# Holographic attention stage: 17 distinct frequencies of the real transform packed into two tiles, and the batch loop written out

**Profile.** How to read it: one execution, slowest core, us unless ns; L and a number is a source line. 1 busy time by engine, 2 the same in 40 slices (tenths; PEclk the granted TensorE clock), 3 DMA queues, 4 the chain that set the end, 5 groups by cost and what they waited for, 6 DMA issues and landing times. The chain is left out here.

```text
span 7203.9 us, 120927 instructions
## 1 busy us (share of the span) xinstructions
PE 5395.3 (75%) x33824; PEld 3072.4 (43%) x33825; DVE 4564.6 (63%) x10303; ACT 3538.1 (49%) x6857; POOL 1694.7 (24%) x5167
## 2 busy tenths in 40 slices
PE   6789666896799579987945566666676664799878
PEld 3468355683344234435622233333333332344355
DVE  4433388335688557752288788888888876577531
ACT  1012222121366226651200999999999991266512
POOL 0030200312000000000000676677666760000000
PEclk9889888897899779998967678877777776799989
DMA  0043100232444253431012111111111112534310
GB/s 31 0 137 110 40 0 0 88 114 101 105 75 80 61 151 60 79 64 45 6 43 85 33 34 33 32 34 34 32 32 34 34 26 61 152 63 74 68 40 23
DMA packets 321652, 416.88 MB, mean 58 GB/s; under 512 B 61665, under 2 KB 208482, under 8 KB 321058
## 3 DMA queue, kind: packets, MB, share of 16 engines
q1 hardware_dynamic: 308770, 377.19, 21.9%
q0 software_dynamic: 12288, 33.57, 1.5%
HBM read 257.30 MB, written 152.04 MB: 57 GB/s over the span
## 5 line engine op out<-in xcount | busy, mean ns | idle before, releaser
L2173 ACT ACTIVATE attn_b_heads_signs<-attn_b_heads_scores,attn_b_heads_at_now 128x256 bf16<-128x256 f32 (+6 forms) x1792 | 1465.0, 819 | 68.8 <-POOLq L2314 32.8
L1705 ACT ACTIVATE ffn_heads_pt<-ffn_heads_sct 128x1024 f32<-128x1024 f32 (+3 forms) x768 | 588.5, 810 | 354.7 <-PE ffn_heads_sct L1636 271.3
L2065 PE MATMUL attn_b_heads_sc<-attn_b_heads_ka,attn_b_heads_qa 96*128 96x512 bf16 (+3 forms) x768 | 319.0, 499 | 482.5 <-DVE attn_b_heads_scores L2352 384.9
L1758 DVE TENSOR_REDUCE ffn_heads_nmax<-ffn_heads_sc 128x1 f32<-128x512 f32 (+1 forms) x896 | 585.7, 687 | 148.8 <-PE ffn_heads_sc L1610 81.2
L1607 PE MATMUL ffn_heads_sc<-ffn_heads_ks,ffn_heads_qs 96*128 96x512 bf16 (+3 forms) x1536 | 484.4, 344 | 72.2 <-DMA ffn_heads_v<-v_rows 58.1
L2407 DVE MAX8 attn_b_heads_below<-attn_b_heads_sc 128x8 f32<-128x256 f32 (+6 forms) x448 | 371.3, 833 | 122.1 <-issue 80.0
L2352 DVE TENSOR_SCALAR_CACHE_REDUCE attn_b_heads_scores<-attn_b_heads_sc 128x128 f32<-128x128 f32 (+7 forms) x512 | 373.3, 757 | 84.9 <-PE attn_b_heads_sc L2068 72.2
L1632 PE MATMUL ffn_heads_sct<-ffn_heads_qs,ffn_heads_ks 99*128 99x512 bf16 (+3 forms) x1536 | 409.6, 329 | 8.7 <-ACT ffn_heads_pt L1705 7.8
L2384 DVE TENSOR_SCALAR_CACHE_REDUCE attn_b_heads_above<-attn_b_heads_scores,attn_b_heads_below 128x256 bf16<-128x256 f32 (+6 forms) x448 | 363.2, 873 | 42.2 <-POOL attn_b_heads_below L2291 42.2
L1705 ACT ACTIVATE attn_a_heads_pt<-attn_a_heads_sct 128x1024 f32<-128x1024 f32 (+3 forms) x384 | 297.1, 812 | 162.5 <-PE attn_a_heads_sct L1636 122.5
L2191 ACT ACTIVATE attn_b_heads_pt<-attn_b_heads_sct 128x512 f32<-128x512 f32 x576 | 333.9, 592 | 81.2 <-PE attn_b_heads_sct L2119 80.2
(11 more groups left out here) (430 smaller groups left out, 12619.0 us busy)
## 6 DMA issues: line engine op xcount, KB each, us to landing
qk<-ffn_qkv_part SPq DMA_DIRECT2D x96, 256.0 KB, 2.2
ffn_heads_qs<-qk SPq DMA_DIRECT2D x192, 128.0 KB, 4.3
ffn_heads_ks<-qk SPq DMA_DIRECT2D x192, 128.0 KB, 6.5
ffn_xs<-rows_sorted SPq DMA_DIRECT2D x36, 512.0 KB, 4.2
products_sorted<-ffn_y SPq DMA_DIRECT2D x36, 512.0 KB, 3.2
v_rows<-ffn_qkv_vt SPq DMA_DIRECT2D x8, 2048.0 KB, 8.0
ffn_heads_v<-v_rows SPq DMA_DIRECT2D x32, 512.0 KB, 8.5
qk<-attn_a_qkv_part SPq DMA_DIRECT2D x48, 256.0 KB, 2.2
```

Of the source, the lines that this page charges most:

```text
L1705: nc.scalar.activation(pt[:, j % PT, 2 * p:2 * p + 2, 0:nb * P], sct[:, p, :, 0:nb * P], ACT.Exp).then_inc(pt_full, 1)
L1758: last = nc.vector.tensor_reduce(flat[:, first:second + 1:step], sc[:, bank, 0:len(fill) * w].rearrange("p (n k) -> p n k", k=w), AX.X, AL ...
L2065: last = nc.tensor.matmul(sc[:, n % 2, lo:hi], q[:, t * P:(t + 1) * P], k[:, lo:hi], start=True, stop=not has and not more)
L2173: last = nc.scalar.activation(signs[:, OFF[t] - P:OFF[t + 1] - P], scores[:, h % 4, OFF[t]:OFF[t + 1]], ACT.Sign, bias=at_now[:, h % 4, 0, ...
```

**Starting point.**

| what | value |
|---|---|
| median of 3 runs | 7216.91 us (7216.82 to 7223.69) |
| the profiled execution, its own time | 7205.72 us |
| its span in the trace | 7203.9 us |
| PE busy (share of the span) | 5395.3 us (75%) |
| DVE busy | 4564.6 us (63%) |
| ACT busy | 3538.1 us (49%) |
| mean granted TensorE clock over the span | 0.85 |

**Computes.**

```python
def _L0_attn_a_ref(x, w_qkv, w_out):
    B, S, D, H = (4, 1024, 256, 8)
    HD = D // H
    b, s, d = x.shape
    q, k, v = jnp.split(x @ w_qkv, 3, axis=-1)
    q = q.reshape(b, s, H, HD)      # k and v likewise
...
    fq = jnp.fft.fft(q, axis=-1)
    fk = jnp.fft.fft(k, axis=-1)
    fv = jnp.fft.fft(v, axis=-1)
    kv = jnp.cumsum(fk * fv, axis=1)
    vals = jnp.fft.ifft(kv * jnp.conj(fq), axis=-1).real.astype(x.dtype)
    return vals.reshape(b, s, d) @ w_out
...
x = L0_attn_a_x                                   # (4, 1024, 256) float32
x = x + _L0_attn_a_ref(_layernorm(x, axis=-1), L0_attn_a_w_qkv, L0_attn_a_w_out)
x = x + _L0_ffn_ref(_layernorm(x, axis=-1), ...)
...
```

**Patch.** A real input's spectrum has 17 distinct frequencies of 32, and the first and last are real. 16 real parts (frequencies 0 to 15) of 8 heads make one tile of 128 partitions. The 15 imaginary parts make the other, with frequency 16's real part in the place of frequency 0's zero imaginary part. The rows of those two real frequencies (partitions 0 to 7) need real products instead of complex ones. So ScalarE makes a second copy of the real part, in which those rows hold the other frequency, and a copy of the imaginary part in which they are zero. This is done for q as well as for k. The transform tables grow from 4 to 8 matrices, and each folding product sums over two blocks. Per batch there is one pass of projections, products and scans instead of two, and half the products of the output projection. Results are added to x two tiles at a time.

The batch loop is written out in Python, and the order changes: TensorE transposes the next batch's rows and projects its k between the current batch's q projection and its output projection. q is copied to SBUF, `xrow` holds a whole batch, and k and q have semaphores of their own. The removed lines, which stand in the listing above, are left out here.

```diff
--- before.py
+++ after.py
@@ -224,105 +224,121 @@
+HF = 16
+ZERO = 8
 def holographic(core, wt_dram, wout_dram, dft_dram, *, statistics):
...
     nc = core.nc
...
+    W = 3
     with Stage(core, "holo") as st:
...
+        wt = st.sb("wt", [P, W * DC, D])
         wout = st.sb("wout", [P, DC, D])
...
+        dft = st.sb("dft", [P, 8, P])
+        wf = st.sb("wf", [P, DC, W, 2, P])
+        wg = st.sb("wg", [P, 2, D])
+        inner = st.sb("inner", [P, 1])
+        xrow = st.sb("xrow", [P, TB, D])
         xt = st.sb("xt", [P, DC, S])
...
+        kre, kre2, kim = (st.sb(n, [P, S]) for n in ("kre", "kre2", "kim"))
+        qre, qre2, qim = (st.sb(n, [P, S]) for n in ("qre", "qre2", "qim"))
         t1, t2, t3, t4 = (st.sb(f"t{i}", [P, S]) for i in range(1, 5))
         kvr, kvi = st.sb("kvr", [P, S]), st.sb("kvi", [P, S])
...
+        ar, ai = st.sb("ar", [P, S]), st.sb("ai", [P, S])
         ps = st.ps("ps", [P, 4, 2, 512])
+        inner_full = st.sem("inner_full")
         fold_full, fold_free = st.sem("fold_full"), st.sem("fold_free")
...
+        row_full, tr_full, xt_full = st.sem("row_full"), st.sem("tr_full"), st.sem("xt_full")
+        kp_full, vp_full, qp_full = st.sem("kp_full"), st.sem("vp_full"), st.sem("qp_full")
+        k_full, q_full = st.sem("k_full"), st.sem("q_full")
         v_used, q_used = st.sem("v_used"), st.sem("q_used")
...
+        a_full, y_full, y_used = st.sem("a_full"), st.sem("y_full"), st.sem("y_used")
         loads = []
         loads.append((wt[:], wt_dram.rearrange("(j p) d -> p j d", p=P)))
         loads.append((wout[:], wout_dram.rearrange("(c p) d -> p c d", p=P)))
         loads.append((dft[:], dft_dram.rearrange("a p n -> p a n")))
         statistics(loads)
         block = st.block()
...
+        NF = W * DC
+        HT = TB // 2
+        def slot(i):
+            return ps[:, i, :, :].rearrange("p a n -> p (a n)")
+        @block.gpsimd
+        def _(pool):
+            nc.gpsimd.memset(inner[:], 1.0)
+            pool.drain()
+            nc.gpsimd.memset(inner[0:ZERO, :], 0.0).then_inc(inner_full, 1)
         @block.tensor
         def _(pe):
...
+            for n in range(NF):
+                if n >= 4:
+                    pe.wait_ge(fold_free, n - 3)
+                for part in range(2):
+                    for j in range(DC):
                         last = nc.tensor.matmul(ps[:, n % 4, 0, part * P:part * P + P],
...
+                                                wt[:, n // DC * DC + j, n % DC * P:(n % DC + 1) * P], dft[:, part * DC + j, :],
+                                                start=(j == 0), stop=(j == DC - 1))
+                last.then_inc(fold_full, 1)
+            for part in range(2):
+                pe.wait_ge(fold_free, NF + part - 3)
+                for j in range(DC):
+                    last = nc.tensor.matmul(ps[:, (NF + part) % 4, 0, 0:D], dft[:, 4 + part * DC + j, :], wout[:, j, :],
+                                            start=(j == 0), stop=(j == DC - 1))
+                last.then_inc(fold_full, 1)
+            pe.wait_ge(fold_free, NF + 2)
+            def transposes(b):
                 for t in range(TB):
                     pe.wait_ge(row_full, b * TB + t + 1)
                     for c in range(DC):
...
+                        o = (c * 2 + t % 2) * P
+                        last = nc.tensor.transpose(ps[:, 2 + t // 4, t // 2 % 2, o:o + P],
+                                                   xrow[:, t, c * P:(c + 1) * P], core.ident[:])
                     if t % 2:
                         last.then_inc(tr_full, 1)
...
+            def project(which, part, at, done):
+                for half in range(2):
+                    for d in range(DC):
+                        last = nc.tensor.matmul(ps[:, at, half, :], wf[:, d, which, part, :],
+                                                xt[:, d, half * 512:(half + 1) * 512],
+                                                start=(d == 0), stop=(d == DC - 1))
+                last.then_inc(done, 1)
+            transposes(0)
+            pe.wait_ge(xt_full, HT)
+            for part in range(2):
+                project(1, part, part, kp_full)
+            for part in range(2):
+                project(2, part, 2 + part, vp_full)
+            for b in range(B):
+                pe.wait_ge(k_full, b + 1)
+                for part in range(2):
+                    project(0, part, part, qp_full)
+                if b + 1 < B:
+                    pe.wait_ge(v_used, b + 1)
+                    transposes(b + 1)
+                    pe.wait_ge(xt_full, (b + 2) * HT)
+                    pe.wait_ge(q_full, b + 1)
                     for part in range(2):
...
+                        project(1, part, part, kp_full)
+                pe.wait_ge(a_full, b + 1)
+                for i in range(HT):
+                    for t in range(2):
+                        for part in range(2):
+                            last = nc.tensor.matmul(ps[:, 2 + i // 2, i % 2, t * D:(t + 1) * D],
+                                                    (ar, ai)[part][:, (2 * i + t) * P:(2 * i + t + 1) * P], wg[:, part, :],
+                                                    start=(part == 0), stop=(part == 1))
+                    last.then_inc(y_full, 1)
+                if b + 1 < B:
                     for part in range(2):
...
+                        pe.wait_ge(y_used, b * HT + 2 * part + 2)
+                        project(2, part, 2 + part, vp_full)
         @block.scalar
         def _(act):
@@ -331,65 +347,80 @@
                 nc.scalar.activation(wf[:, n % DC, n // DC, :, :],
                                      ps[:, n % 4, 0, 0:2 * P].rearrange("p (a f) -> p a f", a=2),
                                      ACT.Copy).then_inc(fold_free, 1)
...
+            for part in range(2):
+                act.wait_ge(fold_full, NF + part + 1)
+                nc.scalar.activation(wg[:, part, :], ps[:, (NF + part) % 4, 0, 0:D], ACT.Copy).then_inc(fold_free, 1)
+            def columns(b):
+                for n in range(HT):
+                    act.wait_ge(tr_full, b * HT + n + 1)
                     nc.scalar.activation(xt[:, :, n * 2 * P:(n + 1) * 2 * P],
...
+                                         ps[:, 2 + n // 2, n % 2, :].rearrange("p (c t) -> p c t", c=DC),
                                          ACT.Copy).then_inc(xt_full, 1)
...
+            def split(b, projected, re, re2, im, done):
+                act.wait_ge(projected, 2 * b + 1)
+                nc.scalar.activation(re2[:], slot(0), ACT.Copy)
+                nc.scalar.activation(re[:], slot(0), ACT.Copy)
+                act.wait_ge(projected, 2 * b + 2)
+                nc.scalar.activation(im[:], slot(1), ACT.Identity, scale=inner[:])
+                act.drain()
+                nc.scalar.activation(re2[0:ZERO, :], ps[0:ZERO, 1, :, :].rearrange("p a n -> p (a n)"), ACT.Copy)
+                act.drain().then_inc(done, 1)
+            act.wait_ge(inner_full, 1)
+            columns(0)
+            split(0, kp_full, kre, kre2, kim, k_full)
+            for b in range(B):
+                if b:
+                    act.wait_ge(q_used, b)
+                split(b, qp_full, qre, qre2, qim, q_full)
+                if b + 1 < B:
+                    columns(b + 1)
+                    act.wait_ge(v_used, b + 1)
+                    split(b + 1, kp_full, kre, kre2, kim, k_full)
         @block.vector
         def _(dve):
...
+            def rows(b):
+                if b:
+                    dve.wait_ge(tr_full, b * HT)
                 for t in range(TB):
...
+                    nc.vector.tensor_scalar(xrow[:, t, :], core.x[:, b * TB + t, :],
+                                            core.mean_var[:, b * TB + t, 0:1], core.rstd[:, b * TB + t:b * TB + t + 1],
                                             ALU.subtract, ALU.mult).then_inc(row_full, 1)
...
+            rows(0)
+            for b in range(B):
+                if b + 1 < B:
+                    rows(b + 1)
+                dve.wait_ge(k_full, b + 1)
+                dve.wait_ge(vp_full, 2 * b + 2)
+                nc.vector.tensor_tensor(t1[:], kre[:], slot(2), ALU.mult)
+                nc.vector.tensor_tensor(t2[:], kim[:], slot(3), ALU.mult)
+                nc.vector.tensor_tensor(t3[:], kre2[:], slot(3), ALU.mult)
+                nc.vector.tensor_tensor(t4[:], kim[:], slot(2), ALU.mult)
+                dve.drain().then_inc(v_used, 1)
+                nc.vector.tensor_tensor_scan(kvr[:], t1[:], t2[:], 0.0, ALU.add, ALU.subtract)
+                nc.vector.tensor_tensor_scan(kvi[:], t3[:], t4[:], 0.0, ALU.add, ALU.add)
+                dve.drain()
+                dve.wait_ge(q_full, b + 1)
+                nc.vector.tensor_tensor(t1[:], kvr[:], qre[:], ALU.mult)
+                nc.vector.tensor_tensor(t2[:], kvi[:], qim[:], ALU.mult)
+                nc.vector.tensor_tensor(t3[:], kvi[:], qre2[:], ALU.mult)
```

(102 more changed lines are left out.)

**Predicted.** The stage was taken as bound by a TensorE-VectorE chain with little overlap, then by TensorE at about 34 us a batch. Its end moves from near 368 to near 185 us, 183 us less, giving 7034 us, range 7018 to 7060.

**Outcome.** New time over old: 0.977, so faster.

| kernel | median | runs |
|---|---|---|
| before | 7216.86 us | 7215.21 to 7223.69, 4 runs |
| after | 7046.58 us | 7045.16 to 7047.76, 4 runs |

The ratio is 0.977, with a 95% interval of 0.9758 to 0.9782: 170.3 us less. The profiled execution of after took 7045.16 us, its trace spans 7043.3 us, and its mean granted clock is 0.848 (0.850 before). The two traces differ by 160.6 us. In a later session 13 runs of the kernel before had a median of 7206.5 us and four of the changed kernel one of 7047.5, which is 159.0 us less.

What follows compares the result with a forecast made beforehand.

Steps and rivals of the forecast that it cites:

- The limit by batch: Changed holographic stage: a batch costs about 34 us, TensorE-bound, instead of 81.9 us.
- VectorE's chain: Products, scans and sums per batch, about 16.5 us, run beside TensorE work of about 19 us, so TensorE stops waiting.
- that sum: Batch period in the changed stage: q 7.0, transposes and copies 5.3, k 7.0, output 7.5, v 7.0, about 34 us.
- q at 7.0 and v at 7.0: Projections of the remaining pass per batch: 24 take 20.9 us, 7.0 for each of k, v and q.
- Transposes and copies: Per batch in the changed stage: transposes stay at 2.8 us, about 2.5 us of ScalarE's copies follow, 5.3 together.
- the output projection at 7.5: Per batch: half of 32 products that took 17.2 us is left, about 7.5 us without the slow start.
- The next k: Projection of the following batch's k on TensorE, 7.0 us per batch.
- later stages are untouched: Layers behind the changed stage: no change in their time, so the stage's 183 us are gained whole.
- The way it could have ended otherwise: Other 6,840 us: granted clock falls from 0.85 to about 0.82, returning 183 us, near 7,220; same 0.02, slower 0.03.

**Why the prediction was right on the total and wrong on the rest of the kernel.**

**The main cause.** The kernel became 170.3 us faster because the holographic stage handles half as many frequency tiles per batch and no longer waits between batches. Its end moved from 367.6 to 186.6 us, 181.0 us earlier; 183 were predicted, and 7034 us for the whole. With the packing alone, in the old order of batches, the stage ended at 218.6 us: packing gives 149.0 us, the new order 32.0.

**The limit by batch.** A period of about 34 us, bound by TensorE, was predicted; it is 33.9 us, of which TensorE is busy for 31.2. VectorE's chain from the first product to the last sum is off the path as forecast: it ends 3.5 us before TensorE is free for the output projection. In the old order the same chain costs 9.72 us of idle TensorE in every batch, and in the new one only in the last.

**The terms of that sum.** q at 7.0 and v at 7.0 were right (7.0 and 6.7). Transposes and copies were put at 5.3 and took 4.6, the output projection at 7.5 and took 6.9. The next k was put at 7.0 and took 8.7. That these misses cancel is luck. The row of k shows why it is longer (columns: start:end, length, PE, PEld, DVE, ACT, POOL, granted clock, DMA share, GB/s; the second line is one microsecond with the lower clock):

```profile
68.04:76.70 8.66, 8.66 (x16) 3.72 (x17) 5.07 (x5) 1.94 (x2) 0.00 (x0) 0.80 0.00 0
...
69.00:70.00 1.00, 1.00 (x2) 0.33 (x1) 1.00 (x2) 0.00 (x0) 0.00 (x0) 0.50 0.00 0
```

TensorE had stood idle for 2.71 us, waiting for ScalarE's copies of the transposed rows; within the first microsecond of k the granted clock fell to 0.50, that is 1.2 GHz, and it was back at 1.00 from 72 us on. It costs 1.7 us in each of three batches.

**The step that failed** is "later stages are untouched", a term put at nothing. Their source is, their time isn't. In the trace the first attention took 10.2 us more, the third feed-forward layer 7.0 and the last one 8.0, against 4.8 us gained elsewhere: 20.4 us net, which is why the trace's gain is 160.6 us and not 181.0. A second trace of the changed kernel lost 19.9 us there. That the forecast of 7034 us missed by only 12.6 is in part luck: it starts from 7216.9 us for the kernel before, and from the 7206.5 us of 13 later runs the same 183 us would have missed the 7047.5 us of the changed kernel beside them by 24.

**What the runs show in its place, for the first attention.** The written-out batches move the loops behind them to other places in TensorE's code. In the first attention's score section the loop used to run some three rounds, 299 us, without a fetch of instructions (13 fetches and 506.0 us in the whole section); moved, it is fetched in each round (41 fetches, 519.5 us). TensorE then stands still for its instructions three times, 6.5 us in total, and behind each stop the granted clock falls to 0.50 for a few microseconds, which costs about as much again: over the loop's later rounds the clock was 0.98 instead of 1.00, and TensorE was busy for 6.9 us more. That the place decides whether the loop is fetched again is shown both ways. With a block of 232 satisfied waits ahead of TensorE's later code, which brings the section's first fetches back to 33, 49 and 65 us after its start (34, 48 and 64 before the change), the changed kernel took 7018.7 us instead of 7047.5, with 13 fetches and 506.8 us there. With 284 such waits the untouched kernel before took 7224.7 us instead of 7206.5, with 41 fetches and 516.0 us.

The Trainium skill, in Runtime: NRT & Kernel Launch, section Instruction fetch mechanics, says that code comes in blocks of 16 KiB, that TensorE's store is 128 KiB, and that a taken branch to a target outside the current window of two pages stalls for a fetch. The trace agrees with the block (0.67 MB in 41 fetches) and, where the loop is fetched again, with the stall. The same section of the Trainium skill says that the store is only two lines, 32 KiB, that prefetch is purely sequential, and that there is no instruction cache to profit from locality. For TensorE the measurement decides otherwise: the loop that takes nine or ten fetches of 16 KB in a round where it is fetched again ran for 299 us with none.

**What stays open.** In the third and the last feed-forward layer the loop was fetched again in all eight traces of this study, and the section's time still went from 515.1 to 531.3 us. In the third one TensorE's stops were as long before the change as after it (6.0 and 5.5 us), and most of the 10.2 us that its section lost is 7.5 us more of busy time at a granted clock of 0.97, where it was 1.00 before. Why a stop lowers the clock in one kernel and not in the other isn't shown. Of the last layer's 8.0 us only 1.4 lie in its score section, and the second trace of the same kernel lost 3.0 us in that layer, so they aren't put down to placement. Two attempts to place one of these loops so that it is kept, with blocks of 20 and of 44 waits, left 41 fetches and 7,050 to 7,055 us: the rule of placement isn't known.

**The way it could have ended otherwise**, a lower granted clock in the other layers, did not come to the 183 us that it was priced at: the mean over the span is 0.848 against 0.850. In the two score sections named above it did come, on a small scale.

**What to carry to other kernels.**

Price a rewritten stage by its own rows, and work out the order of engines for one period: that gave this stage's end within 2 us, though misses in its terms cancelled. Then ask what the new code does to the place of later loops: compare the count of instruction fetches, the "issue" waits and the granted clock in every large loop before and after, even where the source is the same. A few per mille of such a kernel's time can hang on that, and a second trace or a block of idle instructions at the start tells it from drift.

**What the runs showed of the hardware.**

- TensorE can keep a loop that takes nine or ten fetches of 16 KB over its rounds, or fetch it again in each, depending on where it lies: 13 against 41 fetches and 506 to 507 against 514 to 520 us in the first attention's section.
- A stop of about 2 us for instructions can lower the granted clock to 0.50 for some microseconds, and need not. In the first attention after the change it fell behind each of three stops (6.5 us in all, 0.98 over the later rounds). In the third feed-forward layer of the kernel before, three stops of 1.8 to 2.2 us left it at 1.00.
- The granted clock fell after an idle time of 2.71 us ahead of k, and not after one of 0.91 us ahead of the first projections, which ran at 435 ns per matmul record throughout (20.87 us for 48).
